# Expert blocks of a mixture-of-experts layer: where TensorE's sequencer reads the weight column of a block

## The chip, the cores and the metric

The kernel runs on one core of a Trainium2 chip. The metric is the device time of one execution in microseconds (us). A core has a tensor engine (TensorE; the profile calls its matrix multiplications PE and its weight loads PEld), a vector engine (DVE), a scalar engine (ACT), GpSimd (POOL) and a sync engine (SP), and 16 DMA engines. Each engine works through its own list of instructions in order, and they keep step by semaphores. A sequencer in front of each engine takes the list apart: it reads registers, computes addresses, branches, waits and hands the rest to the engine. In the rows below, "PEldq" is TensorE's sequencer and "SPq" that of SyncE.

## The reference, cut to what matters

The input is 32 batches of 256 tokens with 256 features. An attention block and a gated recurrence come first. Their result, `hidden_states`, goes through a mixture of 8 experts, two for each token:

```python
logits = x @ gate_w
probs = softmax(logits)
topk_w, topk_idx = top_k(probs, 2)
topk_w = topk_w / sum(topk_w)
combine = zeros((T, 8)).at[arange(T)[:, None], topk_idx].add(topk_w)
for e in range(8):
    g = silu(x @ gate_proj_w[e])        # 256 -> 512
    u = x @ up_proj_w[e]                # 256 -> 512
    y = (g * u) @ down_proj_w[e]        # 512 -> 256
    out = out + y * combine[:, e:e + 1]
```

## The kernel before, in words

The first 1.2 ms of the execution are a pipeline over the 32 batches that does everything up to the router. It writes each token's row twice, sorted by expert, into `sorted_rows` in device memory. What follows is the expert phase, and only that phase is touched.

**Blocks.** The sorted rows are cut into blocks of 128 rows, each of one expert. 135 blocks can be needed, and the kernel runs 136 (`NBLK`). A table `exp_tab` in on-chip memory holds, for each block, the column at which its expert's weights begin; the same number serves the gate, the up and the down weights, because all three take 1024 columns for an expert.

**Turns.** `ffn_steps` calls `ffn` once a turn, with three blocks at different stages: `n_x`, the newest, is transposed; `n_g`, one block older, gets its gate and up products; `n_d`, two blocks older, gets its down product. The first four turns are written out, then a hardware loop (`Fori`, L404) runs 33 times with four turns in its body, then four turns are written out at the end. `XBUF` is 4, and `par` is a block's number modulo 4. In the first turn of the loop's body `n_d.par` is 2 and `n_g.par` is 3; in the next three turns `n_d` is the block that was `n_g` one turn earlier in the same body.

**A turn on TensorE**, in order: read `exp_tab` for `n_g` into a register (`value_load`, L1514); wait for the transposed block and for two buffers; six gate matmuls (L1522); four transposes of the older block's product (L1531); six up matmuls (L1540); wait for the newest block's rows (`xb_in`) and two transposes of them (L1549); read `exp_tab` for `n_d` (L1552); wait for `gu_T` (L1553) and for a free output buffer (L1558); four down matmuls (L1560), which the trace shows as eight, since each fp32 product takes two passes. A `value_load` with bounds becomes a TENSOR_LOAD from on-chip memory into a register, register operations that work out an address (FUSED_REGOPS), and a SEQ_ASSERT on the bounds.

**Around it.** ACT copies the transposed product (`gu_T`, L925) and computes the silu (L930). DVE makes the high and low parts of the transposed block (L1267, L939), multiplies silu by up (L939), works out the combine weights (L1282, L1286) and scales the down product into `ysb` (L1292). GpSimd adds `ysb` to the output rows by an indirect DMA (L699). SyncE waits until that DMA of block n has landed (`added`), reads a row number (L577) and loads block n + 4 into the same buffer (`xb`, L578). The weights are in fp32, for gate and up as two fp32r parts.

Of the kernel before, what the change touches and what calls it, by code (L numbers as in the profile page):

```python
# [17 lines left out]
NB, NT, D = 32, 256, 256  # L18
NH, HD = 16, 16
HALF = HD // 2  # L20
NE, FF = 8, 512
# [15 lines left out]
XBUF = 4  # L37
# [129 lines left out]
def build(nc, xT, gate_weights, small, early_weights, late_weights, rope_tokens, w_gate, w_up, w_down, out):  # L167
    with ExitStack() as ctx:
        def sb(name, shape, dt=F32):
            return ctx.enter_context(nc.sbuf_tensor(name, shape, dt))  # L170
# [30 lines left out]
        gu_T, ysb = sb("gu_T", [P, 4, P]), sb("ysb", [P, 2, D])  # L201
        wd_all = sb("wd_all", [P, NE * 4 * D])
# [173 lines left out]
        row_tab, exp_tab = sb("row_tab", [P, NBLK], I32), sb("exp_tab", [P, NBLK], I32)  # L376
# [4 lines left out]
        ps_y = ps_job  # L381
# [917 lines left out]
        def _(pe_):  # L1299
            pe_.wait_ge(gate_in, GATE_CONSTS)  # L1300
            for stage, (w, x) in enumerate(((w1_sb, cond_sb), (w2_sb, gh))):
                if stage:
                    pe_.wait_ge(gate_v, 6)
                for c in range(2):
                    for k in range(2):
                        last = pe_.matmul(ps_job[stage][:, c * NB:c * NB + NB], w[:, k, c * P:c * P + P], x[:, k],
                                          start=(k == 0), stop=(k == 1))
# [197 lines left out]
            ).then_inc(table_made, 1)  # L1505
            pe_.wait_ge(tables_ready, 3)

            def ffn(n_x, n_g, n_d):
                if n_g.there:
                    if n_g.i is None and n_g.offset == 0:  # L1510

                        pe_.wait_ge(high_made, PARTS)
                        pe_.wait_ge(low_made, PARTS)
                    at = pe_.value_load(exp_tab[0:1, bass.ds(n_g.index, 1)], min_val=0, max_val=(NE - 1) * 2 * FF)  # L1514
                    pe_.wait_ge(f_xT.sem, f_xT.of(n_g))
                    if n_g.has(2):
                        pe_.wait_ge(f_silu.sem, f_silu.of(n_g.back(2)))
                    if n_g.has(2):
                        pe_.wait_ge(f_gu.sem, f_gu.of(n_g.back(2)))
                    for k in range(2):  # L1520
                        for n, (part, w) in enumerate(((0, wg_high), (0, wg_low), (1, wg_high))):
                            last = pe_.matmul(ps_g[n_g.par % 2], xb_T[:, n_g.par % 2, part, k],  # L1522
                                              w[:, bass.ds(at + k * FF, FF)],
                                              start=(k == 0 and n == 0), stop=(k == 1 and n == 2))
                    last.then_inc(f_g.sem, 1)
                if n_d.there:
                    pe_.wait_ge(f_gu.sem, f_gu.of(n_d))
                    if n_d.has(1):
                        pe_.wait_ge(f_guT.sem, f_guT.of(n_d.back(1)))
                    for k in range(4):  # L1530
                        last = pe_.transpose(ps_tg[:, k * P:k * P + P], gu[:, n_d.par % 2, k * P:k * P + P], ident)  # L1531
                    last.then_inc(f_tg.sem, 1)
                if n_g.there:
                    if n_g.i is None and n_g.offset == 0:

                        pe_.wait_ge(high_made, 2 * PARTS)
                        pe_.wait_ge(low_made, 2 * PARTS)
                    for k in range(2):
                        for n, (part, w) in enumerate(((0, wu_high), (0, wu_low), (1, wu_high))):
                            last = pe_.matmul(ps_u[n_g.par % 2], xb_T[:, n_g.par % 2, part, k],  # L1540
                                              w[:, bass.ds(at + k * FF, FF)],
                                              start=(k == 0 and n == 0), stop=(k == 1 and n == 2))
                    last.then_inc(f_u.sem, 1)
                if n_x.there:
                    pe_.wait_ge(xb_in.sems[n_x.par], xb_in.of(n_x))
                    if n_x.has(1):
                        pe_.wait_ge(f_xT.sem, f_xT.of(n_x.back(1)))
                    for k in range(2):
                        last = pe_.transpose(ps_tx[:, k * P:k * P + P], xb[:, n_x.par, k * P:k * P + P], ident)  # L1549
                    last.then_inc(f_tx.sem, 1)  # L1550
                if n_d.there:
                    at = pe_.value_load(exp_tab[0:1, bass.ds(n_d.index, 1)], min_val=0, max_val=(NE - 1) * 2 * FF)  # L1552
                    pe_.wait_ge(f_guT.sem, f_guT.of(n_d))  # L1553
                    if n_d.i is None and n_d.offset == 0:

                        pe_.wait_ge(down_w_in, 16 * PARTS)
                    if n_d.has(2):
                        pe_.wait_ge(f_out.sem, f_out.of(n_d.back(2)))  # L1558
                    for k in range(4):
                        last = pe_.matmul(ps_y[n_d.par % 2][:, 0:D], gu_T[:, k], wd_all[:, bass.ds(at + k * D, D)],  # L1560
                                          start=(k == 0), stop=(k == 3))
                    last.then_inc(f_y.sem, 1)

            ffn_steps(pe_, ffn, 0, 1, 2)


# [72 lines left out]
```

## Time and profile before

| | |
|---|---|
| median of 3 runs | 1961.56 us (1955.7 to 1963.58) |
| the profiled execution's own time | 1965.49 us |
| its span, first to last instruction | 1963.7 us |
| mean granted TensorE clock over the span | 0.948 of full speed |
| granted clock from 1300 to 1900 us | 1.00 |
| PE busy in the stretch 1300 to 1400 us | 96.48 us of 100 |
| PEld, DVE, ACT, POOL in the same stretch | 77.72, 40.10, 19.58, 27.80 us |

The time of the profiled execution is 1.8 us longer than its span; the 1.8 us lie before the first and after the last instruction of the program. Busy time of PE overlaps: matmuls are pipelined, and their ends are modelled. A PEld row is one weight load, and since each matmul needs its own, the starts of the PEld rows give the pace of TensorE. "Issue" as the cause of a wait says that the engine waited for nothing that the profile shows: its own sequencer had not yet handed over the instruction.

### The profile page before, as it was taken

Reading aid. Unit: us, or ns where it says so; the run is one execution under the profiler, and the core shown is the slowest. Engines: PE = TensorE matmul, PEld = TensorE weight load, DVE = VectorE, ACT = ScalarE, POOL = GpSimd, SP = SyncE. Lnnn points to the kernel's source line nnn. Section 1 sums busy time; section 2 is a strip of 40 time slices with the busy share of each in tenths; the row PEclk is TensorE's granted clock in tenths of the full one; section 3 lists DMA queues with packets and bytes.
Section 4 is the critical chain, followed back from the end, with each engine's and each line's share of the span. In section 5 each row is a group of like instructions: output and inputs, shape, how many; then the busy total and the mean of one; then the engine's idle time right before and its main releaser. Section 6 shows DMA issues by size and latency. Waiting matters only on the chain.

```text
span 1963.7 us, 38431 instructions
## 1 busy us (share of the span) xinstructions
PE 1707.7 (87%) x10530; PEld 1292.7 (66%) x10531; DVE 1231.1 (63%) x2778; ACT 940.7 (48%) x1538; POOL 950.8 (48%) x844
## 2 busy tenths in 40 slices
PE   3789788988898989898888837999999999999997
PEld 2466566666666666666666525777777777777776
DVE  3567788888887889888888674433444334433343
ACT  2366576867686768676776751111111111111111
POOL 4454666766676767675765432222222222222222
PEclk8789899999999999999999868999999999999999
DMA  5536445454545454445353332332333323333232
GB/s 158 114 89 151 112 110 120 118 110 105 123 116 111 110 117 125 102 119 109 92 127 78 128 128 68 49 50 47 50 47 49 48 48 47 50 50 48 46 50 41
DMA packets 138334, 174.73 MB, mean 89 GB/s; under 512 B 15024, under 2 KB 125872, under 8 KB 130224
## 3 DMA queue, kind: packets, MB, share of 16 engines
q1 hardware_dynamic: 111984, 137.93, 29.5%
q0 software_dynamic: 25728, 35.67, 10.8%
q10 hardware_dynamic: 576, 0.56, 0.1%
q8 instruction: 24, 0.39, 0.1%
q14 instruction: 22, 0.18, 0.0%
HBM read 102.98 MB, written 70.59 MB: 88 GB/s over the span
## 4 chain that ended last, share of the span: by engine, by line
PE 46%; DMA 15%; issue 11%; ACT 9%; SPq 8%; DVE 4%; POOL 1%; ACTq 0%; POOLq 0%; DVEq 0%
DMA scores_mem<-q_parts 14%; PE ps_job L1560 12%; PE ps_st L1522 9%; PE ps_st L1540 9%; SPq L494 4%; PE ps_sm L1531 3%; PE ps_sm L1385 3%; PE ps_job L1350 2%; ACT att_mem L739 2%; PE ps_sm L1549 2%; PE ps_job L1322 2%; PE ps_st L1368 2%; ACT stage_mem L768 2%; PE ps_job L1396 2%; DVE stage_mem L939 1%
## 5 line engine op out<-in xcount | busy, mean ns | idle before, releaser
L699 POOL DMA_INDIRECT out_rows<-ysb,xb x136 | 212.1, 1559 | 564.8 <-DVE ysb L1292 536.1
L969 DVE TENSOR_REDUCE mx<-ps_sm 128x2 f32<-128x512 f32 x512 | 332.7, 682 | 123.0 <-PE ps_sm L1385 121.7
L925 ACT COPY gu_T<-ps_sm 128x512 f32<-128x512 f32 x136 | 79.9, 588 | 612.7 <-PE ps_sm L1531 612.7
L1267 DVE CAST xb_T<-ps_sm 128x256 fp32r<-128x256 f32 x136 | 57.8, 425 | 410.0 <-PE ps_sm L1549 410.0
L739 ACT ACTIVATE att_mem<-ps_st 128x1024 f32<-128x1024 f32 x256 | 262.6, 1039 | 90.5 <-PE ps_st L1368 89.7
L1385 PE MATMUL ps_sm<-scores_mem 96*128 96x256 bf16 x1024 | 195.4, 296 | 118.0 <-DMA scores_mem<-q_parts 99.8
L1560 PE MATMUL ps_job<-wd_all,gu_T 128*128 x1088 | 265.7, 387 | 27.8 <-issue 26.7
L1560 PEld LDWEIGHTS ps_job<-wd_all,gu_T 128*128 128x128 f32 x1088 | 195.7, 190 | 66.6 <-issue 44.3
L1385 PEld LDWEIGHTS ps_sm<-scores_mem 96*128 96x128 bf16 x1024 | 91.2, 102 | 199.1 <-issue 71.9
L1522 PE MATMUL ps_st<-wg_high,xb_T 128*128 x544 | 215.6, 437 | 2.3 <-DVE xb_T L939 2.2
L594 POOL TENSOR_TENSOR mid_mem<-stage_mem 128x512 f32<-128x512 f32 x64 | 81.1, 1267 | 255.5 <-ACT stage_mem L726 251.4
L1540 PE MATMUL ps_st<-wu_high,xb_T 128*128 x544 | 204.3, 416 | 0.0
L670 POOL DMA_INDIRECT sorted_rows<-hrow,slots x128 | 148.9, 1164 | 91.3 <-issue 60.7
L1322 PE MATMUL ps_job<-mid_mem 128*128 128x256 f32 x768 | 190.4, 392 | 2.1 <-DVE mid_mem L1124 1.0
L1322 PEld LDWEIGHTS ps_job<-mid_mem 128*128 128x128 f32 x768 | 141.0, 193 | 35.5 <-issue 15.6
L1368 PE MATMUL ps_st<-scores_mem 98*128 98x256 bf16 x1024 | 156.4, 278 | 3.3
L1350 PE MATMUL ps_job<-att_mem 128*32 128x256 f32 x2048 | 153.4, 421 | 4.5 <-ACT att_mem L739 4.2
L1322 PE MATMUL ps_job<-stage_mem 128*128 128x256 f32 x512 | 127.1, 393 | 8.9 <-ACT stage_mem L726 5.4
L1522 PEld LDWEIGHTS ps_st<-wg_high,xb_T 128*128 128x128 f32 x544 | 102.8, 189 | 34.6 <-issue 14.0
L1368 PEld LDWEIGHTS ps_st<-scores_mem 98*128 98x128 bf16 x1024 | 93.8, 99 | 39.0 <-issue 14.0
L1540 PEld LDWEIGHTS ps_st<-wu_high,xb_T 128*128 128x128 f32 x544 | 102.9, 189 | 18.0
L1322 PEld LDWEIGHTS ps_job<-stage_mem 128*128 128x128 f32 x512 | 97.8, 196 | 24.5 <-issue 8.4
(155 smaller groups left out, 3284.6 us busy)
## 6 DMA issues: line engine op xcount, KB each, us to landing
scores_mem<-k_parts SPq DMA_DIRECT2D x192, 128.0 KB, 5.3
xb<-sorted_rows SPq DMA_DIRECT2D x136, 136.0 KB, 2.1
k_parts<-stage_mem SPq DMA_DIRECT2D x32, 384.0 KB, 2.8
q_parts<-stage_mem SPq DMA_DIRECT2D x32, 384.0 KB, 2.8
scores_mem<-q_parts SPq DMA_DIRECT2D x32, 384.0 KB, 8.3
stage_mem<-in_xT SPq DMA_DIRECT2D x32, 256.0 KB, 4.1
scores_mem<-q_parts SPq DMA_DIRECT2D x32, 256.0 KB, 8.7
mid_mem<-in_xT SPq DMA_DIRECT2D x32, 256.0 KB, 4.8
```

Source lines behind the costliest of these rows:

```text
L594: pool.tensor_tensor(t1[:], x, tables[:, 0], ALU.mult).then_inc(g_steps, 1)
L670: pool.indirect_dma_start(out=sorted_rows, out_offset=bass.IndirectOffsetOnAxis(ap=slots[:, e.par, choice, tc:tc + 1], axis=0), in_=hrow[: ...
L699: pool.indirect_dma_start(out=out, out_offset=bass.IndirectOffsetOnAxis(ap=xb[:, n.par, ROW_ID:ROW_ID + 1].bitcast(U32), axis=0), in_=ysb[ ...
L739: act.activation(probs[:, at:at + 2], ps_st[u % 2][:], ACT.Exp, scale=SCALE).then_inc(a_exp.sem, 1)
L969: v.tensor_reduce(mx[:, :, h], ps_sm[h % 2][:], AX.X, ALU.max).then_inc(v_max.sem, 1)
L1322: last = pe_.matmul(bank[name][:, c * NT:c * NT + NT], w[:, k, c * P:c * P + P], x(b)[:, k], start=(k == 0), stop=(k == 1))
L1350: last = pe_.matmul(bank[f"pv{g}"][32 * j:32 * j + 32, 0:NT], v_aug[:, b.par, NH * k + h], probs[:, h % 8, k], start=(k == 0), stop=(k == 1))
L1368: last = pe_.matmul(ps_st[u % 2][:, n, k], k_rows[0:SCORE_ROWS, b.par, h, k * P:k * P + P], q_rows[0:SCORE_ROWS, b.par, h], start=True, st ...
L1385: last = pe_.matmul(ps_sm[h % 2][:, c], q_rows[0:SPLIT_ROWS, b.par, h, c * P:c * P + P], k_rows[0:SPLIT_ROWS, b.par, h], start=True, stop= ...
L1522: last = pe_.matmul(ps_g[n_g.par % 2], xb_T[:, n_g.par % 2, part, k], w[:, bass.ds(at + k * FF, FF)], start=(k == 0 and n == 0), stop=(k = ...
L1540: last = pe_.matmul(ps_u[n_g.par % 2], xb_T[:, n_g.par % 2, part, k], w[:, bass.ds(at + k * FF, FF)], start=(k == 0 and n == 0), stop=(k = ...
L1560: last = pe_.matmul(ps_y[n_d.par % 2][:, 0:D], gu_T[:, k], wd_all[:, bass.ds(at + k * D, D)], start=(k == 0), stop=(k == 3))
```

## The change

The register that holds the column of the gate and up products is kept. `expert_of(n)` is the old `value_load`. At the head of a turn, before any wait, the column for `n_g` is read and remembered in `loaded` under the block's `par`. The column for `n_d` is taken from there in the turns where `n_g` of the turn before wrote it in the same straight piece of code. Where `n_d.par` is 2, in the first turn of the loop's body, the register would have to live over the loop's edge, so there the column for `n_d` is read again, at the head of the turn and in front of the one for `n_g`. The read in front of the down product is gone in all turns. Of 136 reads for `n_d`, 102 go and 34 move.

```diff
+            def expert_of(n):
+                return pe_.value_load(exp_tab[0:1, bass.ds(n.index, 1)], min_val=0, max_val=(NE - 1) * 2 * FF)
+
+            loaded = {}
+
             def ffn(n_x, n_g, n_d):
+                if n_d.there:
+                    down_at = loaded.get(n_d.par) if n_d.par != XBUF - 2 else None
+                    if down_at is None:
+                        down_at = expert_of(n_d)
+                if n_g.there:
+                    gate_at = expert_of(n_g)
+                    loaded[n_g.par] = gate_at
                 if n_g.there:
...
-                    at = pe_.value_load(exp_tab[0:1, bass.ds(n_g.index, 1)], min_val=0, max_val=(NE - 1) * 2 * FF)
                     pe_.wait_ge(f_xT.sem, f_xT.of(n_g))
...
-                                              w[:, bass.ds(at + k * FF, FF)],
+                                              w[:, bass.ds(gate_at + k * FF, FF)],
...
                 if n_d.there:
-                    at = pe_.value_load(exp_tab[0:1, bass.ds(n_d.index, 1)], min_val=0, max_val=(NE - 1) * 2 * FF)
                     pe_.wait_ge(f_guT.sem, f_guT.of(n_d))
...
-                        last = pe_.matmul(ps_y[n_d.par % 2][:, 0:D], gu_T[:, k], wd_all[:, bass.ds(at + k * D, D)],
+                        last = pe_.matmul(ps_y[n_d.par % 2][:, 0:D], gu_T[:, k], wd_all[:, bass.ds(down_at + k * D, D)],
```

## Rows read from the trace of the kernel before

**Rows 1.** The page's busy time of each engine over the span.
```profile
PE 1707.7 (87%) x10530; PEld 1292.7 (66%) x10531; DVE 1231.1 (63%) x2778; ACT 940.7 (48%) x1538; POOL 950.8 (48%) x844
```

**Rows 2.** GpSimd's indirect DMAs by line, expert phase: duration in ns, starts in us.
```profile
L699 POOL DMA_INDIRECT out_rows<-ysb,xb x136: 1556/1560/1616, 1203.9 to 1958.5; - x136
```

**Rows 3.** Waits from 1204 to 1960 us: total us, times, longest us.
```profile
PEld ps_job L1560 <- issue: 44.3, 72, 1.0
...
PE ps_job L1560 <- issue: 26.7, 64, 0.7
...
PEld ps_sm L1549 <- DMA xb<-sorted_rows: 14.1, 43, 1.4
PEld ps_st L1522 <- issue: 11.1, 32, 0.5
```

**Rows 4.** Chain that ended last: start us, us, what.
```profile
1502.30 0.22 PE ps_sm L1549 x2
1502.52 0.54 issue
1503.05 1.99 PE ps_job L1560 x8
```

**Rows 5.** Timeline of TensorE's weight loads, four turns: start us, us, idle time before.
```profile
1502.08 0.20 PEld L1549 LDWEIGHTS ps_sm<-small_sb,xb 128*128 128x128 f32 x2 [0.20 <-DMA xb<-sorted_rows]
1503.05 1.59 PEld L1560 LDWEIGHTS ps_job<-wd_all,gu_T 128*128 128x128 f32 x8 [0.77 <-issue]
1504.67 0.19 PEld L1522 LDWEIGHTS ps_st<-wg_high,xb_T 128*128 128x128 f32 x1
...
1507.87 0.37 PEld L1549 LDWEIGHTS ps_sm<-small_sb,xb 128*128 128x128 f32 x2
1508.20 1.60 PEld L1560 LDWEIGHTS ps_job<-wd_all,gu_T 128*128 128x128 f32 x8
1509.82 0.19 PEld L1522 LDWEIGHTS ps_st<-wg_high,xb_T 128*128 128x128 f32 x1
...
1513.25 0.20 PEld L1549 LDWEIGHTS ps_sm<-small_sb,xb 128*128 128x128 f32 x2 [0.27 <-DMA xb<-sorted_rows]
1514.09 1.59 PEld L1560 LDWEIGHTS ps_job<-wd_all,gu_T 128*128 128x128 f32 x8 [0.64 <-issue]
1515.71 0.19 PEld L1522 LDWEIGHTS ps_st<-wg_high,xb_T 128*128 128x128 f32 x1
...
1518.90 0.37 PEld L1549 LDWEIGHTS ps_sm<-small_sb,xb 128*128 128x128 f32 x2
1519.32 1.59 PEld L1560 LDWEIGHTS ps_job<-wd_all,gu_T 128*128 128x128 f32 x8
1521.29 0.19 PEld L1522 LDWEIGHTS ps_st<-wg_high,xb_T 128*128 128x128 f32 x1 [0.38 <-issue]
...
1524.39 0.35 PEld L1549 LDWEIGHTS ps_sm<-small_sb,xb 128*128 128x128 f32 x2
1525.31 1.59 PEld L1560 LDWEIGHTS ps_job<-wd_all,gu_T 128*128 128x128 f32 x8 [0.57 <-issue]
```

**Rows 6.** TensorE's sequencer at L1552, 1501.9 to 1503 us: ns min/median/max, starts in us.
```profile
L1552 PEldq FUSED_REGOPS  x2: 42/96/151, 1502.1 to 1502.5; - x2
L1552 PEldq TENSOR_LOAD <-exp_tab x1: 305/305/305, 1502.2 to 1502.2; - x1
L1552 PEldq SEQ_ASSERT  x1: 18/18/18, 1502.7 to 1502.7; - x1
```

**Rows 7.** SyncE's load that the transposes at 1513.25 us wait for.
```profile
L578 SPq DMA_DIRECT2D xb<-sorted_rows x1: 333/333/333, 1511.0 to 1511.0; - x1
...
DMA to landing us min/median/max: 2.2/2.2/2.2
```

**Rows 8.** TensorE's sequencer at the loop's edge, 1519.5 to 1520.5 us.
```profile
L404 PEldq COMPARE_BRANCH  x1: 207/207/207, 1519.8 to 1519.8; - x1
```

**Rows 9.** TensorE's sequencer at L1514, 1204 to 1960 us.
```profile
L1514 PEldq TENSOR_LOAD <-exp_tab x133: 297/303/594, 1205.5 to 1946.3; - x133
```

**Rows 10.** Timeline of DVE: the low part of the transposed block.
```profile
1508.97 0.42 DVE L939 TENSOR_TENSOR xb_T<-ps_sm,xb_T 128x256 fp32r<-128x256 f32 x1
```

More of the change, by code:

```diff
@@ L1540, in ffn @@
                             last = pe_.matmul(ps_u[n_g.par % 2], xb_T[:, n_g.par % 2, part, k],
-                                              w[:, bass.ds(at + k * FF, FF)],
+                                              w[:, bass.ds(gate_at + k * FF, FF)],
                                               start=(k == 0 and n == 0), stop=(k == 1 and n == 2))
```

## The prediction

> **What bounds the kernel now.** I read the page first for the busiest engine: PE, 87% of the span [rows 1]. The change sits in the expert phase only, so I went there for its pace. GpSimd's indirect DMA runs once a block; its first and last start, 135 blocks apart, give (1958.5 - 1203.9) / 135 = 5.59 us a block, 22.36 us for the four turns of the loop's body [rows 2]. Then the waits: TensorE's weight loads stand 44.3 us in front of the down product (L1560) for "issue", 72 times among 136 blocks; 14.1 us in front of the transposes (L1549) for the block's rows; 11.1 us in front of the gate product (L1522) for "issue", 32 times, about once per pass of the loop [rows 3]. The chain of waits shows such a pause on the path that sets the end: 0.54 us between transposes and down product [rows 4].
>
> The timeline of weight loads tells which turns pause [rows 5]. Write D for the first load of a down product, G for that of the next gate product, X for that of the next transposes. The four turns from D = 1503.05 to D = 1525.31 take 22.26 us:
>
> second turn of the body: D-G 1.62, G-X 3.20, X-D 0.33, sum 5.15
> third: 1.62, 3.43, 0.84, sum 5.89
> fourth: 1.62, 3.19, 0.42, sum 5.23
> first of the next pass: 1.97, 3.10, 0.92, sum 5.99
>
> So every second turn pauses between X and D, and these are the turns whose transposes wait for their rows (the bracket at 1502.08 and 1513.25 names the DMA). The sequencer explains why: the read of the table there starts at 1502.2, just after the transposes at 1502.08, not before [rows 5, 6]. It stands in order behind the transposes' wait; once the rows land, two transposes cover only some 0.33 us, while address, read, address and assertion hold the sequencer for 1502.1 to 1502.7 and more, 0.6 to 0.75 us, of which 0.042 + 0.305 + 0.151 + 0.018 = 0.52 us is work [rows 6]. Where the rows came early the sequencer is ahead, and X-D is 0.33. At the loop's edge the sequencer pays a branch of 0.207 us and its register work, and D-G is 1.97 instead of 1.62 [rows 5, 8].
>
> Second bound: a buffer's round. The rows for the transposes at 1513.25 were asked for at 1511.0 and landed 2.2 us later, at 1513.2 [rows 7], 10.15 us after D = 1503.05, whose product had to be scaled, added and its buffer refilled. With the start of the load, X can't come sooner than about 10.20 us after the D two turns earlier.
>
> **The change part by part.** *Reads in front of the down product: 102 removed, 34 moved.* X-D becomes what the engine needs, 0.34 us as in the undisturbed turn. The four turns give back 0.92 - 0.34 = 0.58, 0.84 - 0.34 = 0.50, 0.42 - 0.34 = 0.08 and nothing: 1.16 us. What is late next there are the waits for `gu_T` and the output buffer; the turn with 0.33 already passes them. Bounds: 0 if one of them takes over, 1.16 if not; I take 1.16, since that turn is the same work.
>
> *The read at the head of the body's first turn, once per four turns.* It stands behind the branch and in front of the other read, and nothing on TensorE is left to cover it: D-G is already 0.35 above 1.62. Queued behind it are all gate matmuls. Bounds: nothing, if the sequencer gains as much lead in the turn before as the read costs; 0.77, the largest pause in front of a down product in these rows. I take 0.70 for the read, near the pause that it makes today, less 0.15 of lead, because the sequencer no longer reads in front of the fourth turn's down product: D-G becomes 2.52, plus 0.55.
>
> *The single reads at the other three heads* stay: same place, same cover of 1.62 us of down loads, cost 0. If their cover went, each would cost up to 0.29, the distance from the median to the longest read, 0.303 to 0.594 us [rows 9].
>
> *Waits for rows.* With the turns shorter I check each X against 10.20 us after D. First turn, from the D of the third: 1.62 + 3.19 + 0.34 + 2.52 + 3.10 = 10.77, rows are there. Second, from the fourth: 2.52 + 3.10 + 0.34 + 1.62 + 3.20 = 10.78, there. Third, from the first: 1.62 + 3.20 + 0.34 + 1.62 + 3.20 = 9.98, so a wait of 0.22; with a tenth of scatter I take 0.28, against 0.23 now (3.43 - 3.20). Fourth, from the second: 1.62 + 3.48 + 0.34 + 1.62 + 3.19 = 10.25, there. Cost 0.05.
>
> *Sum.* After: 5.16 + 5.44 + 5.15 + 5.96 = 21.71 us, 0.55 below 22.26. The mean of all passes is 22.36; I take half of that 0.10 as waits for rows in the first turn, which the longer head covers, so 0.60 us per pass. Times 33 passes: 20 us. The written-out turns at both ends give under 1 us. The profiled execution took 1965.5 us, 1.8 beyond its span; 1945.5 comes out on that footing. It lies 3.9 us above the median of the runs, so against the median: 1961.6 - 20 = 1942 us.
>
> **A rule weighed.** The Trainium skill, "Advanced Engine Details and Errata", section "Sequencer and Instruction Queues", says that engine instructions wait for their semaphores in the engine's queue and that more of them are queued while a control instruction runs. By that the reads would run far ahead of the transposes, hide, and be worth nothing, rival 1 below; the read at 1502.2, after the wait for the rows at 1502.08, does not agree [rows 5, 6].
>
> **The rivals.** *1. The reads are hidden anyway, or another wait takes their place.* For it: 64 of 136 blocks show no pause. Against it: those are the turns whose rows came early, and the pause is as long as the read. A smaller form belongs here: the gate product needs the transposed block's low part, which ends at 1508.97 + 0.42 = 1509.39, 1.52 us after X = 1507.87 [rows 5, 10]; G comes at 1.95 after X, and after the change every turn has this short distance. If that were late by 0.08 us in all turns, 0.08 x 4 x 33 = 11 us of the gain would go. Time: 1962 in the full form, 1953 in the small one.
>
> *2. The head read costs nothing more*, because the sequencer is that far ahead. The sum is then 21.71 - 0.55 = 21.16, but a buffer's round of 10.20 to 10.30 + 0.34, twice, holds it at about 21.2. (22.36 - 21.2) x 33 = 38 us, 1924; with some of the scatter kept, 35 us, 1927. For it: in undisturbed turns the sequencer runs ahead. Against it: the edge already shows 32 pauses [rows 3].
>
> *3. Slower: reads that run beside weight loads are slow.* Place: the heads, where eight loads of the down product run. Price: all reads at 0.594 instead of 0.303 and no lead: the edge gets 0.29 x 2 + 0.15 = 0.73 more than forecast, three heads 0.29 each, and the wait of 0.28 is covered: 0.73 + 0.87 - 0.28 = 1.32 us per pass. It decides from 0.60; at 1.32 the loss is 0.72 x 33 = 24 us, 1985. For it: the longest rows. Against it: the median of 133 [rows 9]. The Trainium skill, "DMA: Bandwidth & Descriptors", section "Latency and other measured facts", gives about 600 ns as the floor of such a load, by which every read would cost as the longest rows do and the time would be this rival's 1985; the median of 0.303 us here is half of it and decides.
>
> **How the numbers follow.** Forecast 0.62, with its own range of 1933 to 1950: the head at plus 0.77 leaves 0.38 a pass, 12.5 us; at plus 0.25 it leaves 0.9, 29 us. Rival 2: 0.13. Rival 1: 0.11 in the full form, 0.08 in the small one. Rival 3: 0.06. The range 1925 to 1955 takes in rival 2 and the small form of rival 1. Half a per cent, 10 us, is about what a measurement of this kernel can tell from no change: faster 0.62 + 0.13 + 0.03 = 0.78, same 0.11 + 0.05 = 0.16, slower 0.06.
>
> **What would show it.** Right: "issue" in front of L1560 falls from 44.3 us to under 6; "issue" in front of L1522 rises from 11.1 to about 30 us, still some 33 times; pace 5.44 us a block; waits for rows only in the body's third turn. Wrong: if pauses in front of L1560 stay with no read there, the read was not the cause; if D-G at the edge is above 3.1, rival 3; if it is below 2.1, rival 2; if G comes later than 1.7 after D in the other turns, the small form of rival 1.

## The result and the profile after

The changed kernel takes 1937.85 us (median of 4 runs, 1932.96 to 1939.36) against 1961.91 us (1955.7 to 1963.58): ratio 0.9879, 95% interval 0.9851 to 0.9907, or 24 us less. The kernel before has four runs here, one more than in the table above. The forecast was 1942, 20 us less. Its profiled span is 1935.1 us against 1963.7. GpSimd's indirect DMAs, once a block, answer to [rows 2]:

```profile
L699 POOL DMA_INDIRECT out_rows<-ysb,xb x136: 1556/1560/1616, 1201.9 to 1930.1; - x136
```

(1930.1 - 1201.9) / 135 = 5.39 us a block, 21.58 for the four turns of the loop's body, where it was 22.36. The expert phase is 728.2 us long against 754.6; 26.4 of the 28.6 us of span went there, the other 2 lie ahead of the phase, which the change doesn't touch. The down product is now L1570, the gate product L1533, the transposes L1560, all reads L1509. The waits of TensorE from 1204 to 1960 us (total us, times, longest) answer to [rows 3]:

```profile
PEld ps_st L1533 <- issue: 30.8, 33, 1.1
...
PEld ps_sm L1560 <- DMA xb<-sorted_rows: 17.2, 51, 0.7
...
PEld ps_job L1570 <- issue: 1.0, 1, 1.0
```

"Issue" in front of the down product, 44.3 us in 72 places before, is down to 1.0 us in one place, behind the loop at the end of the phase. In front of the gate product it rose from 11.1 to 30.8 us, in 33 places, one for each pass of the loop. The timeline of weight loads over one pass, from the first turn's down product to the next one's, answers to [rows 5]:

```profile
1489.98 1.59 PEld L1570 LDWEIGHTS ps_job<-wd_all,gu_T 128*128 128x128 f32 x8
1491.60 0.19 PEld L1533 LDWEIGHTS ps_st<-wg_high,xb_T 128*128 128x128 f32 x1
...
1494.79 0.37 PEld L1560 LDWEIGHTS ps_sm<-small_sb,xb 128*128 128x128 f32 x2
1495.13 1.60 PEld L1570 LDWEIGHTS ps_job<-wd_all,gu_T 128*128 128x128 f32 x8
1496.75 0.19 PEld L1533 LDWEIGHTS ps_st<-wg_high,xb_T 128*128 128x128 f32 x1
...
1500.29 0.20 PEld L1560 LDWEIGHTS ps_sm<-small_sb,xb 128*128 128x128 f32 x2 [0.39 <-DMA xb<-sorted_rows]
1500.46 1.60 PEld L1570 LDWEIGHTS ps_job<-wd_all,gu_T 128*128 128x128 f32 x8
1502.09 0.19 PEld L1533 LDWEIGHTS ps_st<-wg_high,xb_T 128*128 128x128 f32 x1
...
1505.41 0.23 PEld L1560 LDWEIGHTS ps_sm<-small_sb,xb 128*128 128x128 f32 x2 [0.17 <-DMA xb<-sorted_rows]
1505.61 1.60 PEld L1570 LDWEIGHTS ps_job<-wd_all,gu_T 128*128 128x128 f32 x8
1508.21 0.19 PEld L1533 LDWEIGHTS ps_st<-wg_high,xb_T 128*128 128x128 f32 x1 [1.00 <-issue]
...
1511.29 0.37 PEld L1560 LDWEIGHTS ps_sm<-small_sb,xb 128*128 128x128 f32 x2
1511.63 1.60 PEld L1570 LDWEIGHTS ps_job<-wd_all,gu_T 128*128 128x128 f32 x8
```

With the letters of the prediction (D-G, G-X, X-D): second turn 1.62, 3.19, 0.34; third 1.62, 3.54, 0.17; fourth 1.63, 3.32, 0.20; first of the next pass 2.60, 3.08, 0.34. The pauses between transposes and down product are closed; the price stands at one place, the 2.60 at the loop's edge.

### The profile page after: what moved, and what is told of

Read it like the earlier page. It is cut to its first block, busy times and chain, and to the rows that moved or that the text cites. A ratio compares the mean times of both kernels' runs of the same rounds, so it can differ in the third digit from the quotient of the medians.

```text
span 1935.1 us, 38092 instructions
## 1 busy us (share of the span) xinstructions
PE 1687.5 (87%) x10530; PEld 1284.9 (66%) x10531; DVE 1232.5 (64%) x2778; ACT 940.1 (49%) x1538; POOL 949.7 (49%) x844
## 4 chain that ended last, share of the span: by engine, by line
PE 42%; DMA 17%; issue 11%; ACT 10%; SPq 8%; DVE 5%; POOL 1%; ACTq 0%; POOLq 0%; DVEq 0%
DMA scores_mem<-q_parts 14%; PE ps_job L1570 11%; PE ps_st L1533 9%; PE ps_st L1551 9%; SPq L494 4%; PE ps_sm L1542 3%; PE ps_sm L1385 3%; PE ps_job L1350 2%; ACT att_mem L739 2%; PE ps_sm L1560 2%; DMA out_rows<-ysb,xb 2%; DVE stage_mem L939 2%; PE ps_st L1368 1%; ACT stage_mem L768 1%; PE ps_job L1396 1%
## 5 line engine op out<-in xcount | busy, mean ns | idle before, releaser
L1570 PE MATMUL ps_job<-wd_all,gu_T 128*128 x1088 | 257.2, 379 | 0.8 <-ACT gu_T L925 0.8
L1533 PE MATMUL ps_st<-wg_high,xb_T 128*128 x544 | 215.2, 436 | 20.1 <-issue 17.7
L1570 PEld LDWEIGHTS ps_job<-wd_all,gu_T 128*128 128x128 f32 x1088 | 196.0, 190 | 22.1 <-issue 1.0
L1533 PEld LDWEIGHTS ps_st<-wg_high,xb_T 128*128 128x128 f32 x544 | 102.7, 189 | 54.6 <-issue 33.8
```

## The experiments

Part of the scatter of total times lies ahead of the expert phase: in the nine profiles of this case the phase starts between 1190.1 and 1212.1 us, though the work up to there is the same. So the pace per block, from first to last start of GpSimd's indirect DMA in each profile, stands beside the times. It comes from one execution of each kernel, so how much the pace itself scatters is not measured. The granted clock from 1215 to 1880 us is 1.00 in all nine profiles. Ratios are to the kernel before, in runs on the same chip; its median was 1961.91 us beside the change, 1959.86 beside the next four kernels and 1966.95 beside the last three. Where means of turns are given below, they are taken over all passes of the loop but the first in the timeline of weight loads, 32 with four buffers; with eight, over all 16.

| kernel | DMA starts, us | us a block | median, us | ratio (95%) |
|---|---|---|---|---|
| before | 1203.9 to 1958.5 | 5.59 | 1961.91 | 1 |
| changed | 1201.9 to 1930.1 | 5.39 | 1937.85 | 0.9879 (0.9851 to 0.9907) |
| read_put_back | 1212.1 to 1968.2 | 5.60 | 1966.24 | 1.0027 (0.9999 to 1.0054) |
| edge_read_twice | 1190.1 to 1940.5 | 5.56 | 1961.51 | 0.9999 (0.9970 to 1.0028) |
| edge_read_later | 1193.0 to 1906.1 | 5.28 | 1916.04 | 0.9802 (0.9743 to 0.9860) |
| read_ahead | 1202.0 to 1917.2 | 5.30 | 1925.16 | 0.9824 (0.9748 to 0.9899) |
| before_8 | 1196.4 to 1892.3 | 5.15 | 1904.39 | 0.9703 (0.9645 to 0.9761) |
| after_8 | 1196.9 to 1900.2 | 5.21 | 1906.08 | 0.9703 (0.9644 to 0.9761) |
| later_8 | 1194.8 to 1889.8 | 5.15 | 1902.14 | 0.9691 (0.9631 to 0.9751) |

The theory on trial: a read costs TensorE time only where the sequencer meets it too late, behind transposes whose rows came late, or at the loop's edge behind the branch. The rivals: the number of reads sets the pace, or the kept register does.

**The read put back behind the wait** (read_put_back), in the changed kernel:

```diff
                 if n_d.there:
+                    expert_of(n_d)
                     pe_.wait_ge(f_guT.sem, f_guT.of(n_d))
```

> The changed kernel, with a read whose value nobody uses put back in front of the down product in all turns, behind the wait for rows. Theory: transposes to down product rise again to 0.85 us in the body's third turn, whose rows are late, and stay below 0.45 in the others, whose rows are early; the edge keeps its second read, now without lead, about 2.7 us; four turns about 22.5 us: 1938 + 0.9 x 33 = about 1968 us. Rival (keeping the register, not the missing read, made the gain, or the pause was the wait for gu_T): 1938 us.

Measured 1966.24 us. The down product is L1571 there. Its waits from 1204 to 1960 us, and an edge and a third turn from the timeline:

```profile
PEld ps_st L1533 <- issue: 32.3, 34, 1.3
PEld ps_job L1571 <- issue: 23.8, 40, 0.8
```

```profile
1504.78 1.59 PEld L1571 LDWEIGHTS ps_job<-wd_all,gu_T 128*128 128x128 f32 x8
1507.40 0.19 PEld L1533 LDWEIGHTS ps_st<-wg_high,xb_T 128*128 128x128 f32 x1 [1.03 <-issue]
...
1521.17 0.20 PEld L1560 LDWEIGHTS ps_sm<-small_sb,xb 128*128 128x128 f32 x2 [0.38 <-DMA xb<-sorted_rows]
1521.99 1.59 PEld L1571 LDWEIGHTS ps_job<-wd_all,gu_T 128*128 128x128 f32 x8 [0.61 <-issue]
```

With the read back and the register still kept, the pause is back: 0.82 us between transposes and down product in the turn whose rows are late, 0.17 without it. The gain was the missing read. Of 44.3 us of pauses 23.8 return, not all: X-D of the first turn, 0.89 in the mean in the kernel before, is 0.40 here, below the 0.45 expected; behind the longer edge its transposes wait for rows in 1 of 32 passes instead of 11. The edge is at 2.62 in the pass shown and at 2.55 in the mean, where about 2.7 was expected.

**The read at the edge made twice** (edge_read_twice):

```diff
                     if down_at is None:
+                        expert_of(n_d)
                         down_at = expert_of(n_d)
```

> The changed kernel, with the read for the down product at the head of the body's first turn made twice. Theory (nothing covers the sequencer at the loop's edge): down product to next gate product at the edge goes from 2.53 to about 3.2 us, all of it lost: 1938 + 0.7 x 33 = about 1961 us. Rival (sequencer has lead there, so that a further read is covered in part): 1938 to 1946 us.

Measured 1961.51 us. The edge in the timeline (the gate product is L1534):

```profile
1502.86 1.59 PEld L1571 LDWEIGHTS ps_job<-wd_all,gu_T 128*128 128x128 f32 x8
1506.09 0.19 PEld L1534 LDWEIGHTS ps_st<-wg_high,xb_T 128*128 128x128 f32 x1 [1.64 <-issue]
```

3.23 us from D to G where the change has 2.60 in its pass (in the mean 3.17 and 2.54): one more read, 0.63 us, nothing of it covered. 33 of them are 21 us, and the pace is 5.56 against 5.39, 22 us over 135 blocks.

**The edge's read made later in the turn** (edge_read_later), in the changed kernel:

```diff
-                if n_d.there:
-                    down_at = loaded.get(n_d.par) if n_d.par != XBUF - 2 else None
-                    if down_at is None:
-                        down_at = expert_of(n_d)
                 if n_g.there:
                     gate_at = expert_of(n_g)
...
+                if n_d.there:
+                    down_at = loaded.get(n_d.par) if n_d.par != XBUF - 2 else None
+                    if down_at is None:
+                        down_at = expert_of(n_d)
                 if n_x.there:
                     pe_.wait_ge(xb_in.sems[n_x.par], xb_in.of(n_x))
```

> The changed kernel, with the one read that it still makes for the down product (first turn of the loop's body) taken from the head of the turn to the place ahead of the wait for the newest block's rows. Theory (the read at the loop's edge is bare there and hidden further on): from down product to next gate product at the edge 1.97 us instead of 2.53, a wait for rows of some 0.1 us comes back in that turn, four turns about 20.95 instead of 21.58: 1938 - 20 = about 1918 us. Rival (the 34 reads cost the same wherever they are): 1938 us as the change.

Measured 1916.04 us. As many reads as the change makes, and by the medians 22 us less. The intervals of the two ratios just overlap; the pace, 5.28 against 5.39 or 15 us over 135 blocks, points the same way. The waits from 1204 to 1960 us (the gate product is L1529), and the edge with the turn behind it in the timeline:

```profile
PEld ps_sm L1560 <- DMA xb<-sorted_rows: 30.6, 85, 1.4
...
PEld ps_st L1529 <- issue: 8.3, 32, 0.4
```

```profile
1489.98 1.59 PEld L1570 LDWEIGHTS ps_job<-wd_all,gu_T 128*128 128x128 f32 x8
1491.75 0.19 PEld L1529 LDWEIGHTS ps_st<-wg_high,xb_T 128*128 128x128 f32 x1 [0.18 <-issue]
...
1495.24 0.20 PEld L1560 LDWEIGHTS ps_sm<-small_sb,xb 128*128 128x128 f32 x2 [0.44 <-DMA xb<-sorted_rows]
```

The edge falls to 1.77, in the mean to 1.85, below the 1.97 expected. Some of it comes back as waits for rows, 30.6 us instead of 17.2: four turns take 4 x 5.28 = 21.1 us, not 20.95. What is left to gain lies in the waits for rows, the buffers' round: later_8, below, is this kernel with eight buffers, and its pace is 5.15.

**All reads kept, made ahead of the wait** (read_ahead), in the kernel before:

```diff
+                if n_d.there:
+                    down_at = pe_.value_load(exp_tab[0:1, bass.ds(n_d.index, 1)], min_val=0, max_val=(NE - 1) * 2 * FF)
                 if n_x.there:
                     pe_.wait_ge(xb_in.sems[n_x.par], xb_in.of(n_x))
...
-                    at = pe_.value_load(exp_tab[0:1, bass.ds(n_d.index, 1)], min_val=0, max_val=(NE - 1) * 2 * FF)
                     pe_.wait_ge(f_guT.sem, f_guT.of(n_d))
```

> The kernel before, with the read for the down product moved ahead of the wait for the newest block's rows; no register is kept, so all 136 reads for the down product stay. Theory (the read costs because it stands in order behind the wait for late rows): the sequencer has time at that place in all turns, transposes to down product take 0.17 to 0.34 us, the loop's edge stays at 1.97 us, four turns take about 20.9 us against 22.36 before and 21.58 after the change: 1962 - 1.45 x 33 = about 1914 us, faster than the change itself. Rival (the number of reads in a turn sets the sequencer's pace): no gain, about 1962 us.

Measured 1925.16 us, with runs from 1912.55 to 1938.69. That is 11 us above what was expected; the wide runs leave the time alone unclear against the change (the intervals of the ratios overlap). The pace is clear, 5.30 a block, near edge_read_later's. All 272 reads are made, none shows as a pause in front of the down product (L1561) inside the loop, and the waits for rows are long again:

```profile
PEld ps_sm L1551 <- DMA xb<-sorted_rows: 30.2, 80, 1.6
...
PEld ps_st L1522 <- issue: 8.1, 27, 0.4
...
PEld ps_job L1561 <- issue: 1.0, 1, 1.0
```

So neither the number of reads nor the kept register sets the pace.

**Eight buffers instead of four**, in three kernels:

```diff
-XBUF = 4
+XBUF = 8
```

> The kernel before, with 8 buffers for a block's rows instead of 4 (XBUF), which also makes the loop's body 8 turns long. The reads in front of the down product all stay. Theory (a read costs only behind late rows): the rows are loaded four turns earlier, no transposes wait, the sequencer is ahead, and the reads hide: transposes to down product 0.34 us in all turns, 5.18 us a block against 5.59: about 1907 us. Rival (the read costs in itself, rows late or not): only the 15.6 us of waits for rows go, about 1946 us.

> The changed kernel with 8 buffers and a body of 8 turns. Theory: there is no pause left for the change to remove, and its bare second read at the loop's edge, now 16 times, costs 0.55 us each: 16 x 0.55 = 9 us slower than the kernel before with 8 buffers, about 1916 us. Rival (the change gains whatever the rows do): 20 us or so faster than the kernel before with 8 buffers.

> The changed kernel with 8 buffers, a body of 8 turns and the remaining read ahead of the wait for rows. Theory: the edge is back at 1.97 us, so as the kernel before with 8 buffers, about 1907 us, and 9 us faster than the changed kernel with 8 buffers. Rival (fewer reads free the sequencer and shorten all turns): below 1900 us.

Measured 1904.39, 1906.08 and 1902.14 us. In before_8, with all its reads in place, these are the sequencer's reads at L1552 from 1500 to 1507.8 us, with first and last start, and the timeline of the same two turns:

```profile
L1552 PEldq TENSOR_LOAD <-exp_tab x2: 299/304/308, 1499.9 to 1505.0; - x2
```

```profile
1502.21 0.37 PEld L1549 LDWEIGHTS ps_sm<-small_sb,xb 128*128 128x128 f32 x2
1502.56 1.59 PEld L1560 LDWEIGHTS ps_job<-wd_all,gu_T 128*128 128x128 f32 x8
...
1507.36 0.38 PEld L1549 LDWEIGHTS ps_sm<-small_sb,xb 128*128 128x128 f32 x2
1507.70 1.60 PEld L1560 LDWEIGHTS ps_job<-wd_all,gu_T 128*128 128x128 f32 x8
```

The read runs 2.3 us ahead of the transposes (1499.9 and 1502.21, 1505.0 and 1507.36) instead of 0.1 behind their start as in [rows 5, 6], and the down product follows after 0.35. The rows of these transposes had landed some 20 us before. The reads cost nothing where the rows are there in time. With a body of 8 turns the loop's edge also comes half as often; that touches the gate product, not the pauses in front of the down product, which are down to 1.0 us in one place here too. In after_8 the edge still pays, 16 times:

```profile
PEld ps_st L1533 <- issue: 10.3, 16, 0.9
```

against 1.6 us in before_8 and none in later_8. The edge is 2.24 us in the mean there and 1.74 in before_8, 16 x 0.50 = 8 us, and the pace says 5.21 against 5.15, 7 us over the phase. The times say 2 us with intervals of over ten, so they don't decide whether the change costs anything on top of eight buffers: about what was expected, 9 us, stands in the trace and is not shown in the times. later_8, eight buffers with the last read in a covered place, has the lowest median, 3.1% below the kernel before; from before_8 it can't be told apart.

## Why the prediction was right, and where it was off

*What bounds the kernel.* Right. The pause was the read behind a late wait: it goes when the read goes (the change), comes back with it (read_put_back), and goes too when the read only moves ahead of the wait (read_ahead) or the rows come early (before_8). One reading was too narrow: the pausing turns were said to be those whose transposes wait for rows. In the kernel before the first turn pauses in 30 of 32 passes and its transposes wait in 11. At 1525.31 the down product pauses 0.57 us, with no wait in front of the transposes at 1524.39 [rows 5]. These are the load of that block's rows and the read at L1552 behind them:

```profile
L578 SPq DMA_DIRECT2D xb<-sorted_rows x1: 333/333/333, 1522.3 to 1522.3; - x1
...
DMA to landing us min/median/max: 2.1/2.1/2.1
```

```profile
L1552 PEldq TENSOR_LOAD <-exp_tab x1: 300/300/300, 1524.5 to 1524.5; - x1
```

The rows land at 1522.3 + 2.1 = 1524.4, just in time for the transposes, and the read follows at 1524.5. In all 121 turns between 1215 and 1890 us the read of the kernel before starts 0.04 to 0.23 us after the rows' landing, by the trace's semaphore events. So it is late, with transposes that wait or not, wherever the rows land too shortly ahead of them: rows 0.69 us ahead of the transposes (those at 1507.87) cost nothing in X-D, rows 0.49 ahead (1518.90) 0.08 us, rows 0.04 or 0.05 ahead (1502.08, 1513.25, 1524.39) 0.5 us and more.

The rule of the Trainium skill that was weighed ("Advanced Engine Details and Errata", "Sequencer and Instruction Queues"), by which the reads would have hidden, would have left the time at 1962.

*Reads in front of the down product, 1.16 us a pass.* The direction was right, the size too small: this is the term that was mis-sized. In the mean of 32 passes the four X-D add up to 2.56 us before and 1.10 after, so 1.46 came back. By turn, from the first to the fourth, it is 0.56, 0.09, 0.64 and 0.17; forecast were 0.58, nothing, 0.50 and 0.08. One cause is that a single pass was taken for all: the second turn pauses in 5 of 32 passes and the fourth in 4. The other cause lies in the third and fourth turn. The step said that X-D "becomes what the engine needs, 0.34 us as in the undisturbed turn". In the turns that still wait for rows it is 0.17 and 0.20. The 0.34 belongs to transposes that waited for nothing; where they waited for their rows, their two loads take less. Why is not shown. That it is so stood in [rows 5]: 0.20 us for the two loads at 1502.08 and 1513.25, 0.37 at 1507.87 and 1518.90. It should have been read from there.

*The head read, plus 0.55.* 2.60 in the pass shown, 2.52 forecast; in the mean of 32 passes D-G went from 1.94 to 2.54, plus 0.60, and the waits agree, 30.8 us against "about 30". That a further read costs 0.63 there without any cover is shown by edge_read_twice. The parts of the term fared worse than its sum: 0.70 for the read was above the 0.63 that a further one measured, and the 0.15 of lead, "because the sequencer no longer reads in front of the fourth turn's down product", did not show. read_put_back has that read again, and its edge is 2.55. That two errors nearly cancelled was luck. Rival 2, a head read for nothing, fell.

*Waits for rows.* Forecast in the body's third turn alone, 0.28; it is 0.39 there, and the fourth turn waits too, 0.17. Since the third turn was shorter than forecast by the 0.17 above, the fourth came early to its own rows: part of the first error was paid back here. Where transposes wait they come 10.31 and 10.28 us after the D two turns earlier, near the 10.20 of the buffer's round plus the scatter allowed for it. In the mean the four G-X grew by 0.09 in all; forecast were 0.05 more in the third turn and, for the mean pass, 0.05 less in the first.

*The sum.* 21.71 us for the pass forecast, 21.65 in the pass shown, from 1489.98 to 1511.29 + 0.34. The mean pass gained more, 22.36 - 21.58 = 0.78, where 0.60 was taken: the mean before lay 0.10 above its pass, the mean after lies 0.07 below its own. The means of the three terms account for it: 1.46 - 0.60 - 0.09 = 0.77. 0.78 x 33 = 26 us, the phase's 26.4. So the forecast of 20 us came near the 24 measured with one term 0.30 too small and the others 0.05 and 0.09 too kind.

*The rivals.* The small form of rival 1, a late low part of the transposed block, would have moved G beyond 1.7 us after D; it stands at 1.62 or 1.63 in the three turns without the edge. Rival 3, slow reads beside weight loads, would have taken the edge above 3.1; only a second extra read did that. Of the 166 reads in the trace of the changed kernel this is the row for the phase:

```profile
L1509 PEldq TENSOR_LOAD <-exp_tab x166: 296/302/546, 1204.3 to 1918.1; - x166
```

Reads of up to 0.546 us do occur, and the median is as before. The figure of some 600 ns from the Trainium skill's "DMA: Bandwidth & Descriptors", section "Latency and other measured facts", is not what these reads cost: their median is 0.302 us.

## What to carry to other kernels

In this kernel a register read on TensorE's sequencer costs by its place in the list: ahead of the wait that ends last it is free, behind it, or at the loop's edge, it is bare. So before a read is saved, try to move it in front of the wait: read_ahead kept all reads and did at least as well by its pace, 5.30 against 5.39. And ask why the wait behind which it stood was late: four more row buffers took away the pauses of both kinds and gave 3.0%, more than twice what the change gave.

## What the runs showed that was not expected

The loop's edge is not a fixed price. From down product to next gate product it was 1.94 us in the mean before, 1.85 in edge_read_later and 1.63 in later_8, where no "issue" in front of the gate product is left in the waits: with lead enough, the sequencer also takes the branch of 0.207 us [rows 8] under the down product's loads. And the start of the expert phase scattered by 22 us between profiles of kernels with the same work ahead of it, nearly as much as the whole change is worth. What moves it was not looked into. The pace of the phase leaves this scatter out, though one profile of each kernel doesn't show how steady the pace is.
